# Expert tiles taken in pairs: late chunks of the second layer as products in the two row halves

## The chip, the cores and the metric

The kernel runs as one program on one core of a Trainium2 chip. The metric is device time in microseconds (us), the median of several executions, 1417.29 us before the change. All profile lines come from one profiled execution. TensorE (PE) does matrix products and transposes, VectorE (DVE) and ScalarE (ACT) work on elements, GpSimd (POOL) issues the indirect DMAs, SyncE (SP) the direct ones.

## The reference

The input x is 4 x 512 tokens of 256 features in float32. The block is: attention "a", a mixture of experts, attention "b", and the same mixture of experts again, each on a layernorm of x and added to x. The experts are what matters here:

```python
scores = jax.nn.softmax(xt @ Wg.T, axis=-1)                 # 16 experts
...
topi = jax.lax.top_k(masked, TOPK)[1]                       # 4 per token
weights = jnp.take_along_axis(scores, topi, axis=1) * ROUTE_SCALE
...
h = jax.nn.silu(jnp.einsum('td,eid->eti', xt, W1)) * jnp.einsum('td,eid->eti', xt, W3)
expert_out = jnp.einsum('eti,edi->etd', h, W2)              # 176 inner values
y = jnp.einsum('etd,te->td', expert_out, combine)
z = jax.nn.silu(xt @ Ws1.T) * (xt @ Ws3.T) @ Ws2.T          # shared expert
```

## The kernel before

The program is written engine by engine; instructions of an engine run in the order written, and semaphores (`wait_ge`, `then_inc`) join the engines. The stages follow each other: attention a, its output, experts "f", attention b, its output, experts "h". The two expert stages run the same code (`pe_ffn`, `act_ffn`, `dve_ffn`, `pool_ffn`, `sp_ffn_slots`).

**An expert stage.** The 2048 tokens choose four experts each, so 8192 token copies are sorted by expert into slots of a DRAM tensor `x_slots`, in at most `NJ` = 80 tiles of 128 rows, each tile of one expert. POOL writes the copies there with 64 indirect DMAs per stage (`scatter`, L525), each of 128 rows. SP reads the tiles back (`load`, L391) into a ring of `XR` = 8 buffers, after reading each tile's row from `first_row` (L394). A tile then goes through:

- `turn_in` (L1577): PE transposes the tile's two 128x128 chunks into PSUM (`t_ps` and `o_ps` in turn), and ACT copies them out as `xgT` (`tile_in`, L696).
- `first_layer` (L1587): two float32 products, 352 columns each, with the expert's W1 and W3; the expert's number is read from `tile_e` into a register (`expert`, L1582) and picks the weights. The result lies in one of two PSUM buffers `s_ps[:, j % 2]`.
- `silu` on ACT (L701) and `inner` on DVE (L1157), the product of the two halves, 176 columns, to `hs`. `hs` is padded with zeros to 256 columns.
- `turn_inner` (L1594): two transposes of `hs`, and `turned` on DVE (L1162), a copy of 256 columns to `hsT`.
- `second_layer` (L1600): two float32 products of 256 columns with the expert's W2. The second has 48 real rows and 80 rows of zeros (`w2` is padded on the host).
- `result` on DVE (L1169), a copy to the ring `yt` of 8, and `result_out` on POOL (L531), an indirect DMA to `y_tok`.

Each float32 product is recorded as two matmuls with a weight load each, each transpose as one. On DVE, `where` works out, once in four tiles and in three pieces, where the results of the next four tiles go (`dest`).

**Order.** PE runs, for tile j: `turn_in(j+2)`, `turn_inner(j)`, `first_layer(j+1)`, `expert(j+2)`, `second_layer(j)`. Ahead of the loop it does `turn_in` of tiles 0 and 1, two `expert` reads, and `first_layer(0)`. DVE runs `turned(j)`, a piece of `where`, `inner(j+1)`, `result(j)`.

**POOL and SP.** Of the 64 scatters, 44 are issued before the first result. POOL then waits for the result of tile 0, and goes on with `result_out(j)` and two more scatters for each of the first 8 tiles, one more for each later tile, until the last 4 are out; so 20 scatters stand behind `result_out(0)`. The tokens of the first ten blocks fill tiles 0 to 23 for certain, and SP may load those early; before it loads tile `EARLY` = 24 it waits at L403 for all scatters (`scat1`). SP works through its loads in order.

**After the tiles**, SP waits for all stores of results and reads `y_tok` back (L415), and DVE adds them into x (L990).

Of the kernel before, what the change touches and what calls it, by code (L numbers as in the profile page):

```python
# [58 lines left out]
XR = 8  # L59
EARLY_T = 10  # L60
# [22 lines left out]
def build(nc, ins, out):  # L83
    ctx = ExitStack()
    with ctx:
# [16 lines left out]
        arena = sb("arena", [P, max(o_p + RING * 1024, o_w + 3 * 512 + 2 * INTER, o_w + 2048)])  # L102
# [12 lines left out]
        xgT = arena[:, o_w:o_w + 512].rearrange("p (a c t) -> p a c t", a=2, c=CE)  # L115
        hs = arena[:, o_w + 512:o_w + 1024].rearrange("p (a i) -> p a i", a=2)
        hsT = arena[:, o_w + 1024:o_w + 1536].rearrange("p (a c t) -> p a c t", a=2, c=2)
        gate = arena[:, o_w + 1536:o_w + 1536 + 2 * INTER].rearrange("p (a i) -> p a i", a=2)
# [6 lines left out]
        w2 = arena2[:, :].rearrange("p (c e d) -> p c e d", c=2, e=NE)  # L125
        scratch = sb("scratch", [P, 3 * 320 + G * TB * 34 + T])
# [177 lines left out]
        def sp_move_maxima(sp, s, hp):  # L304

            sp.wait_ge(sm(s + "_m_evac"), hp + 1)
            h0 = 8 * (hp % 2)
            for par in range(2):
                r = 64 * par + KQ
                sp.dma_start(qT[r:r + 3, h0:h0 + 8, :], mT[24 * par:24 * par + 24, :]).then_inc(sm(s + "_m_rows"), 16)  # L310
# [33 lines left out]
        def sp_attn(sp, s):  # L344
# [20 lines left out]
            for n in range(SLOT_N - G):  # L365
                if n % 4 == 3:
                    sp_move_maxima(sp, s, (n + 1) // 4)
                sp.wait_ge(sm(s + "_st_done"), 5 * n + 5)
# [6 lines left out]
        def sp_ffn_weights(sp, f, attn):  # L375
# [7 lines left out]
            for c in range(CE):  # L383
                sp.dma_start(w13[:, c], ins["w13"][c * P:(c + 1) * P]).then_inc(sm(n + "e"), 16)
                sp.dma_start(w2[:, c], ins["w2"][:, c * P:(c + 1) * P, :].rearrange("e p d -> p e d"))\
                    .then_inc(sm(n + "e"), 16)

        def sp_ffn_slots(sp, f):
# [9 lines left out]
            for j in range(NJ):  # L398
# [5 lines left out]
                load(row_of(j), j % XR)  # L404

# [60 lines left out]
        def pool_m_split(pool, s, hp):  # L466
# [5 lines left out]
            pool.wait_ge(sm(s + "_m_done"), hp + 1)  # L472
# [3 lines left out]
            pool.tensor_tensor(ms[:, :, :, 2, :], rest, ms[:, :, :, 1, :], ALU.subtract).then_inc(sm(s + "_m_split"), 1)  # L476

        def pool_causal(pool, s, n, u):


            pool.wait_ge(sm(s + "_exp_done"), 5 * n + u + 1)
# [6 lines left out]
            else:  # L488
                p, pattern = p.rearrange("p (a c) -> p a c", a=4)[:, :, 0:P], [[0, 4], [1, P]]
            pool.affine_select(p, p, pattern, ALU.is_ge, 0.0, base=0, channel_multiplier=-1)\  # L490
                .then_inc(sm(s + "_masked"), 1)
# [147 lines left out]
        def act_ot(act, s, n):  # L639

            act.wait_ge(sm(s + "_p_free"), 5 * n + 5)
            act.activation(oT_sb[:], o_ps[:], ACT.Copy).then_inc(sm(s + "_ot_evac"), 1)

        def act_slot(act, s, n):
            for u in range(UNITS):
# [3 lines left out]
                act.wait_ge(sm(s + "_st_done"), U + 1)  # L649
                if U >= RING:  # L650
                    act.wait_ge(sm(s + "_p_free"), U + 1 - RING)
                act.activation(p_ring[:, U % RING, :], pair_ps[:, pair_at("T", n, u)].rearrange("p a c -> p (a c)"),  # L652
                               ACT.Exp, scale=SCALE).then_inc(sm(s + "_exp_done"), 1)
# [1051 lines left out]
```

## Time and profile before

| | |
|---|---|
| median of 3 runs | 1417.29 us (1415.76 to 1417.82) |
| profiled execution, device time | 1416.28 us |
| profiled execution, first to last instruction | 1414.5 us |
| PE busy | 1181.7 us, 84% |
| DVE busy | 941.1 us, 67% |
| POOL busy | 575.2 us, 41% |
| ACT busy | 549.4 us, 39% |
| mean granted clock of TensorE | 0.911 |

The page gives busy times by engine and by group of instructions. The chain of waits tells which work ended last at each moment; a timeline gives instructions in order of time, neighbours of one kind merged, with in brackets how long the engine had been idle and what released it. Windows give busy times for chosen stretches. A granted clock of 1.00 is 2.4 GHz, one of 0.50 is 1.2 GHz.

### The profile page before, as it was taken

What the parts mean: (1) busy time and instruction counts of PE and PEld (TensorE: products, weight loads), DVE (VectorE), ACT (ScalarE), POOL (GpSimd) and SP (SyncE); (2) the same over time, 40 slices, a digit from 0 to 9 for tenths busy, and PEclk for the clock granted to TensorE, in tenths of its full rate; (3) what the DMA queues carried; (4) which work ended last, traced back from release to release, by engine and by line L of the source; (5) the groups of instructions that cost most, each with busy time, mean ns of one, the idle gap of its engine ahead of it and who ended that gap; (6) DMA issues with size and microseconds to landing.
All of it is one profiled execution on the core that took longest, in us unless ns stands there. A gap on an engine that the chain in (4) does not pass through costs nothing.

```text
span 1414.5 us, 25464 instructions
## 1 busy us (share of the span) xinstructions
PE 1181.7 (84%) x8726; PEld 705.7 (50%) x8726; DVE 941.1 (67%) x2063; ACT 549.4 (39%) x907; POOL 575.2 (41%) x825
## 2 busy tenths in 40 slices
PE   3666999998799899999367799999868989999970
PEld 2332444442565577777233344444346557777750
DVE  4688989881863355555588799999466624555548
ACT  1112777779321122222121377777832112222210
POOL 1634444334007574333222445554610475633330
PEclk9676999999879899999688899999986999999995
DMA  4552333310812444332633422211061134533326
GB/s 135 160 148 84 120 108 118 117 37 2 317 34 107 125 149 137 110 109 90 250 111 111 149 58 59 59 54 54 3 253 61 62 116 141 157 102 114 104 89 267
DMA packets 109340, 161.96 MB, mean 114 GB/s; under 512 B 17632, under 2 KB 84000, under 8 KB 108704
## 3 DMA queue, kind: packets, MB, share of 16 engines
q1 hardware_dynamic: 92768, 117.89, 27.0%
q0 software_dynamic: 13824, 38.29, 7.3%
q10 hardware_dynamic: 2624, 4.16, 1.1%
q8 instruction: 73, 1.20, 0.4%
q14 instruction: 51, 0.42, 0.1%
HBM read 87.87 MB, written 68.49 MB: 111 GB/s over the span
## 4 chain that ended last, share of the span: by engine, by line
PE 57%; DVE 23%; ACT 6%; POOL 6%; issue 5%; DMA 3%; SPq 0%; ACTq 0%; POOLq 0%; DVEq 0%
PE pair_ps L1587 14%; PE pair_ps L1600 10%; PE o_ps L1389 9%; POOL x_slots L525 5%; DVE x_sb L990 4%; ACT arena L652 4%; DVE nm L885 4%; DVE bm L885 3%; PE pair_ps L1254 3%; PE pair_ps L1594 3%; PE t_ps L1415 2%; PE pair_ps L1339 2%; PE pair_ps L1319 2%; PE pair_ps L1344 2%; DVE bst L736 2%
## 5 line engine op out<-in xcount | busy, mean ns | idle before, releaser
L652 ACT ACTIVATE arena<-pair_ps 128x1024 f32<-128x1024 f32 x320 | 322.8, 1024 | 134.8 <-PE pair_ps L1314 79.0
L490 POOL TENSOR_SCALAR_AFFINE_SELECT arena<-arena 128x512 f32<-128x512 f32 (+1 forms) x320 | 174.1, 544 | 238.4 <-ACT arena L652 238.4
L885 DVE TENSOR_REDUCE nm<-pair_ps 128x2 f32<-128x1024 f32 (+1 forms) x192 | 232.7, 1222 | 34.7 <-PE pair_ps L1363 31.0
L531 POOL DMA_INDIRECT y_tok<-xnT,dest x160 | 153.4, 959 | 210.5 <-DVE xnT L1169 149.5
L1587 PE MATMUL pair_ps<-arena 128*128 x640 | 219.6, 467 | 1.8 <-ACT arena L696 1.8
L525 POOL DMA_INDIRECT x_slots<-y_sb,slot_i x128 | 123.1, 962 | 177.2 <-DVE slot_i L1077 138.1
L1389 PE MATMUL o_ps<-arena 128*9 128x512 f32 (+7 forms) x2048 | 176.3, 439 | 4.0 <-POOL arena L490 4.0
L1600 PE MATMUL pair_ps<-arena 128*128 x640 | 164.5, 380 | 1.2 <-DVE arena L1162 1.2
L885 DVE TENSOR_REDUCE bm<-pair_ps 128x8 f32<-128x1024 f32 x128 | 155.4, 1218 | 9.0 <-PE pair_ps L1363 5.6
L1157 DVE TENSOR_TENSOR arena<-arena,pair_ps 128x176 f32<-128x176 f32 x160 | 54.1, 338 | 159.5 <-ACT arena L701 159.5
L1600 PEld LDWEIGHTS pair_ps<-arena 128*128 128x128 f32 x640 | 120.2, 190 | 44.8 <-issue 11.9
L1587 PEld LDWEIGHTS pair_ps<-arena 128*128 128x128 f32 x640 | 111.0, 194 | 37.3 <-issue 4.3
L701 ACT ACTIVATE arena<-pair_ps 128x176 f32<-128x176 f32 x160 | 50.7, 317 | 172.7 <-PE pair_ps L1587 172.7
L1547 PE MATMUL pair_ps<-arena 128*128 128x512 f32 (+1 forms) x192 | 91.5, 624 | 0.0
L1363 PE MATMUL pair_ps<-c_b 64*128 64x128 bf16 (+1 forms) x1280 | 86.2, 213 | 0.0
L1169 DVE COPY xnT<-pair_ps 128x256 f32<-128x256 f32 x160 | 68.0, 425 | 25.2 <-PE pair_ps L1600 17.1
L1363 PEld LDWEIGHTS pair_ps<-c_b 64*128 64x128 bf16 x1280 | 61.9, 100 | 34.6 <-issue 6.0
L1339 PE MATMUL pair_ps<-arena 48*128 48x512 bf16 x256 | 52.1, 402 | 29.5 <-ACT arena L652 18.1
L1254 PE MATMUL pair_ps<-xnT,wqkv 128*128 128x512 f32 x112 | 64.3, 716 | 8.2 <-DVE arena L774 8.2
L1162 DVE COPY arena<-pair_ps 128x256 f32<-128x256 f32 x160 | 68.0, 425 | 3.6 <-PE pair_ps L1594 1.8
L1389 PEld LDWEIGHTS o_ps<-arena 128*9 128x9 f32 (+1 forms) x2048 | 38.9, 93 | 52.0 <-issue 30.2
L1314 PE MATMUL pair_ps<-arena 51*128 51x512 bf16 x256 | 51.0, 394 | 14.7 <-DVE bm L885 7.5
(203 smaller groups left out, 1729.4 us busy)
## 6 DMA issues: line engine op xcount, KB each, us to landing
arena<-x_slots SPq DMA_DIRECT2D x160, 132.0 KB, 2.4
arena<-y_tok SPq DMA_DIRECT2D x12, 1024.0 KB, 7.0
arena<-in_w SPq DMA_DIRECT2D x4, 2816.0 KB, 17.0
x_slots<-hw SPq DMA_DIRECT2D x20, 528.0 KB, 3.0
arena<-in_w SPq DMA_DIRECT2D x4, 2048.0 KB, 17.7
arena<-q_a SPq DMA_DIRECT2D x64, 96.0 KB
arena<-q_b SPq DMA_DIRECT2D x64, 96.0 KB
y_sb<-y_tok SPq DMA_DIRECT2D x4, 1024.0 KB, 13.9
```

The costliest lines, as they stand in the source:

```text
L490: pool.affine_select(p, p, pattern, ALU.is_ge, 0.0, base=0, channel_multiplier=-1)\
L525: pool.indirect_dma_start(x_slots, bass.IndirectOffsetOnAxis(ap=slot_i[:, t, k:k + 1], axis=0), y_sb[:, t, :], None).then_inc(sm("scat0" i ...
L531: pool.indirect_dma_start(y_tok, bass.IndirectOffsetOnAxis(ap=dest[:, j:j + 1], axis=0), yt[:, j % XR, :], None).then_inc(sm(f"store{j % X ...
L652: act.activation(p_ring[:, U % RING, :], pair_ps[:, pair_at("T", n, u)].rearrange("p a c -> p (a c)"), ACT.Exp, scale=SCALE).then_inc(sm(s ...
L885: dve.tensor_reduce(dst, src, X, ALU.max, negate=not 2 <= u < 4).then_inc(sm(s + "_max_done"), 1)
L1254: mm = pe.matmul(pair_ps[:, 0, i % 2], wqkv[:, c, i * P:(i + 1) * P], xnT2[:, b % 2, c, :], start=c == 0, stop=c == CE - 1)
L1339: pe.matmul(ps, q_of(g, h, KQ, 3 * P, T), k_of(s, g, h, KQ, 0, T), start=True, stop=False, skip_group_check=True)
L1363: mm = pe.matmul(blocks[:, :, 64 * half:64 * half + 64], mask_h[lo:lo + 64, half * P:half * P + P], ident_b[lo:lo + 64, lo:lo + 64].unsque ...
L1389: mm = pe.matmul(o_ps[32 * h:32 * h + vw, T - c:T], v_all[:, g, TB * b + j, v0:v0 + vw], p_ring[:, U % RING, a:a + c], start=j == 0, stop= ...
L1547: mm = pe.matmul(st_ps[0:m, k % 2, 512 * a:512 * a + 512], ws13[:, a, e, r:r + m], xnT_all[:, e, b * T:(b + 1) * T], start=e == 0, stop=e ...
L1587: mm = pe.matmul(s_ps[:, q % 2, 0:2 * INTER], xgT[:, q % 2, c, :], w13[:, c, ds(e, 1), :].rearrange("p a i -> p (a i)"), start=c == 0, sto ...
L1600: mm = pe.matmul(st_ps[:, q % 2, 512:512 + E], hsT[:, q % 2, c, :], w2[:, c, ds(e, 1), :].rearrange("p a d -> p (a d)"), start=c == 0, sto ...
```

## The change

Tiles are worked on in pairs p = (2p, 2p+1).

- PE turns the four chunks of a pair in one go (into all of `t_ps` or `o_ps`), and ACT copies them with one instruction of 512 columns (`pair_in`).
- `inner` writes the first 128 inner values of each tile to `hs1`; once per pair one DVE instruction writes the last 48 of both tiles to `hs2`, which has 64 columns for each. Three transposes take the place of four: `hs1` of both tiles, and `hs2`, whose transpose has tile 2p in rows 0 to 47 and tile 2p+1 in rows 64 to 111. `turned` copies 384 columns once per pair.
- `second_layer` does the two full products (128 rows) of the pair, then the two late ones of 48 rows: one in rows 0 to 47 for tile 2p, one in rows 64 to 111 for tile 2p+1, to different PSUM banks.
- `w2` isn't padded any more. The late rows for tile 2p+1 must lie in rows 64 to 111: SP loads them for each pair from DRAM into a ring of `WR` = 8 places (`late2`), behind the load of tile 2p+1, with a register read of its own. 40 more DMAs of 48 rows x 256 per stage; the initial load of the late chunk shrinks from 128 to 48 rows.
- PE's order for pair p: `turn_in(p+2)`, both `expert` reads for pair p+1, `turn_inner(p)`, both first layers of pair p+1, `second_layer(p)`. Ahead of the loop: `turn_in` of pairs 0 and 1, two reads, two first layers.
- The pieces of `where` come in every second pair.
- Elsewhere some semaphores of the two attention stages are joined into one with an offset (`t_...`), and one `hold` became a plain wait. No work is changed there.

```diff
+WR = 8
...
+        xgT = arena[:, o_w:o_w + 1024].rearrange("p (a h c t) -> p a h c t", a=2, h=2, c=CE)
+        hs = arena[:, o_w + 1024:o_w + 1408]
+        hs1 = hs[:, 0:256].rearrange("p (h i) -> p h i", h=2)
+        hs2 = hs[:, 256:384].rearrange("p (h i) -> p h i", h=2)
+        hsT = arena[:, o_w + 1408:o_w + 1792].rearrange("p (c t) -> p c t", c=3)
...
+        late2 = w2[64:64 + INTER - P, 1]
...
-                sp.dma_start(w2[:, c], ins["w2"][:, c * P:(c + 1) * P, :].rearrange("e p d -> p e d"))\
+                rows = min(P, INTER - c * P)
+                sp.dma_start(w2[0:rows, c], ins["w2"][:, c * P:c * P + rows, :].rearrange("e p d -> p e d"))\
                     .then_inc(sm(n + "e"), 16)
...
                 load(row_of(j), j % XR)
+                if j % 2 == 1:
+                    p = j // 2
+                    if p >= WR:
+                        sp.wait_ge(sm("e_y_mm"), 2 * (p - WR) + 2 + past(f, NJ))
+                    e = sp.value_load(tile_e[0:1, j:j + 1], min_val=0, max_val=NE - 1)
+                    sp.dma_start(late2[:, p % WR, :], ins["w2"][ds(e, 1), P:INTER, :].rearrange("a p d -> p (a d)"))\
+                        .then_inc(sm(f"wl{p % WR}"), 16)
...
-            dve.wait_ge(sm(s + "_s_done"), SPAIRS * m + u + 1)
+            dve.wait_ge(sm("t_s_done"), SPAIRS * m + u + 1 + ahead(s, SPAIRS * SLOT_N))
...
-            tile_in(0, 0)
-            tile_in(1, 1)
-            silu(0, 0)
-            for j in range(NJ):
-                if j + 2 < NJ:
-                    tile_in(j + 2, j + 2)
-                if j + 1 < NJ:
-                    silu(j + 1, j + 1)
+            pair_in(0)
+            pair_in(1)
+            silu(0)
+            silu(1)
+            for p in range(NJ // 2):
+                if p + 2 < NJ // 2:
+                    pair_in(p + 2)
+                if p + 1 < NJ // 2:
+                    silu(2 * p + 2)
+                    silu(2 * p + 3)
...
-            def inner(j, q):
+            def inner(j):
                 dve.wait_ge(sm("e_gate"), j + 1 + past(f, NJ))
-                dve.tensor_tensor(hs[:, q % 2, 0:INTER], gate[:, q % 2, :], s_ps[:, q % 2, INTER:2 * INTER], ALU.mult)\
+                dve.tensor_tensor(hs1[:, j % 2, :], gate[:, j % 2, 0:P], s_ps[:, j % 2, INTER:INTER + P], ALU.mult)\
                     .then_inc(sm("e_hs"), 1)
+                if j % 2 == 1:
+                    dve.tensor_tensor(hs2[:, :, 0:INTER - P], gate[:, :, P:INTER], s_ps[:, :, INTER + P:2 * INTER], ALU.mult)\
+                        .then_inc(sm("e_hs"), 1)
...
+            for p in range(NJ // 2):
+                more = p % 2 == 1 and p + 1 < NJ // 2
+                turned(p)
+                if more:
+                    where(p // 2 + 1, 0)
+                if p + 1 < NJ // 2:
+                    inner(2 * p + 2)
+                if more:
+                    where(p // 2 + 1, 1)
+                if p + 1 < NJ // 2:
+                    inner(2 * p + 3)
+                if more:
+                    where(p // 2 + 1, 2)
+                result(2 * p)
+                result(2 * p + 1)
...
+            def turn_inner(p):
+                for c in range(3):
+                    pe.wait_ge(sm("e_hs"), 3 * p + c + 1 + past(f, 3 * NJ // 2))
+                    mm = pe.transpose(st_ps[:, 0, c * P:(c + 1) * P], hs[:, c * P:(c + 1) * P], ident_f)
                 mm.then_inc(sm("e_h_tr"), 1)
...
+            def second_layer(p, e0, e1):
+                pe.wait_ge(sm("e_hT_ev"), p + 1 + past(f, NJ // 2))
+                k2 = INTER - P
+                for h, e in ((0, e0), (1, e1)):
+                    pe.matmul(st_ps[:, h, 512:512 + E], hsT[:, h, :], w2[:, 0, ds(e, 1), :].rearrange("p a d -> p (a d)"),
+                              start=True, stop=False, skip_group_check=True)
+                pe.wait_ge(sm(f"wl{p % WR}"), 16 * (p // WR + 1 + past(f, NJ // 2 // WR)))
+                pe.matmul(st_ps[:, 0, 512:512 + E], hsT[0:k2, 2, :], w2[0:k2, 1, ds(e0, 1), :].rearrange("p a d -> p (a d)"),
+                          start=False, stop=True, skip_group_check=True).then_inc(sm("e_y_mm"), 1)
+                pe.matmul(st_ps[:, 1, 512:512 + E], hsT[64:64 + k2, 2, :], late2[:, p % WR, :],
+                          start=False, stop=True, skip_group_check=True).then_inc(sm("e_y_mm"), 1)
...
+            turn_in(0)
+            turn_in(1)
+            e = {j: expert(j) for j in range(2)}
+            for j in range(2):
+                first_layer(j, e[j])
+            for p in range(NJ // 2):
+                if p + 2 < NJ // 2:
+                    turn_in(p + 2)
+                if p + 1 < NJ // 2:
+                    for j in (2 * p + 2, 2 * p + 3):
+                        e[j] = expert(j)
+                turn_inner(p)
+                if p + 1 < NJ // 2:
+                    for j in (2 * p + 2, 2 * p + 3):
+                        first_layer(j, e[j])
+                second_layer(p, e.pop(2 * p), e.pop(2 * p + 1))
```

## Rows read from the trace of the kernel before

**Rows 1.** The page: busy time of an engine, share of the span, instructions.
```profile
PE 1181.7 (84%) x8726; PEld 705.7 (50%) x8726; DVE 941.1 (67%) x2063; ACT 549.4 (39%) x907; POOL 575.2 (41%) x825
```
**Rows 2.** Windows, stage f: busy us by engine, granted clock, DMA share.
```profile
484.00:682.00 198.00, 197.28 (x948) 150.10 (x946) 104.45 (x333) 55.86 (x157) 94.61 (x99) 1.00 0.39 116
```
**Rows 3.** The chain of waits, 470 to 500: start us, us, what.
```profile
496.37 1.19 PE pair_ps L1587 x4
497.56 0.86 PE pair_ps L1600 x4
498.42 0.22 PE t_ps L1577 x2
498.64 0.22 PE pair_ps L1594 x2
```
**Rows 4.** Timeline, one tile: start us, us, engine, line, operation, tiles, [idle before].
```profile
486.03 0.42 DVE L1169 COPY xnT<-pair_ps 128x256 f32<-128x256 f32 x1 [0.18 <-PE pair_ps L1600]
...
487.45 1.03 PE L1600 MATMUL pair_ps<-arena 128*128 x4
487.65 0.32 ACT L701 ACTIVATE arena<-pair_ps 128x176 f32<-128x176 f32 x1 [1.02 <-PE pair_ps L1587]
488.07 0.34 DVE L1157 TENSOR_TENSOR arena<-arena,pair_ps 128x176 f32<-128x176 f32 x1 [0.89 <-ACT arena L701]
...
488.53 0.38 PE L1594 MATMUL pair_ps<-c_f,arena 128*128 128x128 f32 x2
```
**Rows 5.** Timeline in attention a: from whole rows to halves, and to four column parts.
```profile
302.11 0.27 PE L1415 MATMUL t_ps<-c_f,scratch 128*128 128x128 f32 x1
302.31 0.10 PEld L1319 LDWEIGHTS pair_ps<-arena 51*128 51x128 bf16 x2 [0.17 <-issue]
...
307.49 0.19 PE L1363 MATMUL pair_ps<-c_b 64*128 64x64 bf16 x2
307.61 0.62 PE L1389 MATMUL o_ps<-arena 128*9 128x256 f32 x8
...
307.83 0.40 PE L1389 MATMUL o_ps<-arena 128*9 128x256 f32 x4
```
**Rows 6.** Timeline, end of stage f: products after a wait and without one.
```profile
679.15 1.03 PE L1600 MATMUL pair_ps<-arena 128*128 x4
680.09 0.44 PE L1594 MATMUL pair_ps<-c_f,arena 128*128 128x128 f32 x2
681.13 1.13 PE L1600 MATMUL pair_ps<-arena 128*128 x4 [0.60 <-DVE arena L1162]
```
**Rows 7.** Instructions of line 1582 in PE's sequencer: duration ns min/median/max, first and last start.
```profile
L1582 PEldq TENSOR_LOAD <-tile_e x160: 297/432/728, 477.8 to 1364.3; - x160
L1582 PEldq FUSED_REGOPS  x160: 151/151/165, 478.4 to 1364.8; - x160
```
**Rows 8.** Timeline, start of stage f: loads by SP, and what waits for them.
```profile
475.67 0.34 SPq L391 DMA_DIRECT2D arena<-x_slots  x1
477.83 0.69 PE L1577 MATMUL o_ps<-c_f,arena 128*128 128x128 f32 x2 [0.40 <-DMA arena<-x_slots]
478.15 0.34 SPq L391 DMA_DIRECT2D arena<-x_slots  x1
479.47 2.71 PE L1587 MATMUL pair_ps<-arena 128*128 x4 [0.95 <-ACT arena L696]
480.32 0.17 DVE L1180 TENSOR_TENSOR where_k<-arena,slot_id 128x16 f32<-128x16 f32 x1 [6.59 <-DMA arena<-x_slots]
```
**Rows 9.** Windows from 473.90: granted clock 0.50 while the stage starts.
```profile
473.90:484.10 10.20, 5.63 (x14) 3.12 (x15) 1.59 (x7) 1.47 (x4) 2.25 (x3) 0.50 0.51 144
```
**Rows 10.** Timeline, POOL's indirect DMAs in stage f, and SP's load of tile 24.
```profile
487.22 0.96 POOL L531 DMA_INDIRECT y_tok<-xnT,dest  x1 [10.46 <-DVE xnT L1169]
...
526.41 0.96 POOL L525 DMA_INDIRECT x_slots<-y_sb,slot_i  x1 [0.30 <-issue]
529.67 0.34 SPq L391 DMA_DIRECT2D arena<-x_slots  x1
```

More of the change, by code:

```diff
@@ L639, in act_ot @@
         def act_ot(act, s, n):
-            act.wait_ge(sm(s + "_p_free"), 5 * n + 5)
-            act.activation(oT_sb[:], o_ps[:], ACT.Copy).then_inc(sm(s + "_ot_evac"), 1)
+            act.wait_ge(sm("t_p_free"), 5 * n + 5 + ahead(s, UNITS * SLOT_N))
+            act.activation(oT_sb[:], o_ps[:], ACT.Copy).then_inc(sm("t_ot_evac"), 1)
         def act_slot(act, s, n):
@@ L1191, in dve_ffn @@
                 where(0, piece)
-            inner(0, 0)
-            for j in range(NJ):
-                turned(j, j % 4)
-                if j // 4 + 1 < NJ // 4:
-                    where(j // 4 + 1, j % 4 - 1)
-                if j + 1 < NJ:
-                    inner(j + 1, (j + 1) % 4)
-                result(j)
+            inner(0)
+            inner(1)
+            for p in range(NJ // 2):
[13 more added lines that the diff above has]
+                result(2 * p + 1)
         @block.vector
@@ L1572, in pe_ffn, with turn_in @@
                     shared_in(k + 2)
-            def turn_in(j, q):
-                pe.wait_ge(sm(f"load{j % XR}"), 16 * (j // XR + 1 + past(f, LOADS)))
-                for c in range(CE):
-                    mm = pe.transpose((t_ps if q % 2 == 0 else o_ps)[:, c * P:(c + 1) * P],
-                                      xg[:, j % XR, c * P:(c + 1) * P], ident_f)
-                mm.then_inc(sm("e_x_tr"), 1)
+            def turn_in(p):
+                for j in (2 * p, 2 * p + 1):
+                    pe.wait_ge(sm(f"load{j % XR}"), 16 * (j // XR + 1 + past(f, LOADS)))
+                    for c in range(CE):
+                        at = (2 * (j % 2) + c) * P
+                        mm = pe.transpose((t_ps if p % 2 == 0 else o_ps)[:, at:at + P],
+                                          xg[:, j % XR, c * P:(c + 1) * P], ident_f)
+                    mm.then_inc(sm("e_x_tr"), 1)
@@ L1595, in turn_inner @@
                 mm.then_inc(sm("e_h_tr"), 1)
-            def second_layer(j, q, e):
-                pe.wait_ge(sm("e_hT_ev"), j + 1 + past(f, NJ))
-                for c in range(2):
-                    mm = pe.matmul(st_ps[:, q % 2, 512:512 + E], hsT[:, q % 2, c, :],
-                                   w2[:, c, ds(e, 1), :].rearrange("p a d -> p (a d)"), start=c == 0, stop=c == 1)
-                mm.then_inc(sm("e_y_mm"), 1)
+            def second_layer(p, e0, e1):
[9 more added lines that the diff above has]
+                          start=False, stop=True, skip_group_check=True).then_inc(sm("e_y_mm"), 1)
@@ L1604, in pe_ffn @@
             pe.wait_ge(sm(f + "_we"), 4 * 16)
             pe.wait_ge(sm("e_hs0"), 1 + past(f, 1))
-            turn_in(0, 0)
-            turn_in(1, 1)
-            e = {0: expert(0), 1: expert(1)}
-            first_layer(0, 0, e[0])
-            for j in range(NJ):
-                if j + 2 < NJ:
-                    turn_in(j + 2, j + 2)
-                turn_inner(j, j)
-                if j + 1 < NJ:
-                    first_layer(j + 1, j + 1, e[j + 1])
-                if j + 2 < NJ:
-                    e[j + 2] = expert(j + 2)
-                second_layer(j, j, e.pop(j))
+            turn_in(0)
@@ L1692 @@
         "w13": np.concatenate([n(L0_ffn_W1).transpose(2, 0, 1), n(L0_ffn_W3).transpose(2, 0, 1)], 2),
-        "w2": np.concatenate([n(L0_ffn_W2).transpose(0, 2, 1), np.zeros((NE, 2 * P - INTER, E), np.float32)], 1),
+        "w2": n(L0_ffn_W2).transpose(0, 2, 1),
         "ws1": n(L0_ffn_Ws1).T, "ws3": n(L0_ffn_Ws3).T, "ws2": n(L0_ffn_Ws2).T,
```

107 lines of the change are left out of this document (50 added, 57 removed).

## The prediction

> **What bounds the kernel now.** I read the busy times first [rows 1]: PE is busy for 84% of the span, the most of all engines, but that is an average over stages. So I took windows over an expert stage, the only part that the change alters. Stage f from 484 to 682 has PE busy 197.28 of 198.00 us, DVE 104.45, POOL 94.61, ACT 55.86 [rows 2]. PE is the bound there and hardly idle. The chain of waits says the same and gives the price of each step: four matmuls of a first layer 1.19 us, four of a second layer 0.86, two transposes 0.22, two more 0.22 [rows 3]. A tile costs 2.49 us, a pair 4.97. One matmul of a first layer is therefore 0.297, of a second 0.216, a transpose 0.109. The reader should see that ACT, DVE and PE hold a loop with little slack: silu starts at 487.65, `inner` ends at 488.41, and the transposes that need it start at 488.53 [rows 4].
>
> **What leaves PE's work.** Per pair one transpose of eight goes: 0.11. The four late matmuls cost 4 x 0.216 = 0.86 now. If the two row halves work at the same time, they take two steps of 0.216 = 0.43. The trace has no float32 products in row halves. The nearest row is L1389, float32 products in four column parts: eight matmuls begin and end within 0.62 us [rows 5], four start at 307.61 to 307.63 and four at 307.83, so each part does its first matmul beside the others, then its second. In row halves there are bf16 products, two that start together and take 0.34 as one. I take full overlap; the other bound is none, 0.86. The code order is first and second matmul of one half, then of the other, as in L1389.
>
> **What is added to PE's work.** Changing between whole rows and halves. In: the last whole-row transpose starts at 302.11 and streams 0.11, the first weights for a half load at 302.31, a gap of 0.09 to 0.10 though nothing was waited for. Out: the last half-row matmul starts at 307.49 with 0.03 of work, the next weights load at 307.61, a gap of 0.09 [rows 5]. Behind such a gap the weights aren't loaded ahead, and float32 weights cost more than bf16 ones: second-layer matmuls after a wait take 1.13 for four in place of 1.03, transposes 0.44 for two in place of 0.38 [rows 6]. So 0.10 + 0.10 in, 0.09 + 0.06 out: 0.35 per pair. The lower bound is nothing, if the chip sees the coming change early; the upper is 0.50, if the two halves load their first weights one after the other. The Trainium skill says in TensorEngine Tiling (Array Packing), Key Properties, that a change of tiling mode drains TensorE. The gaps in the rows agree with it and give it a size that the page lacks.
>
> A pair then costs PE 7 x 0.109 + 8 x 0.297 + 4 x 0.216 + 0.43 + 0.35 = 4.78, where it was 4.97: a gain of 0.19, a third of the 0.54 that the matmul count promises.
>
> **Does PE stay the bound?** Three transposes now wait for the pair's last `hs2`. After the first layers end, silu starts 0.20 later (the next matmul starts at 487.45, silu at 487.65), takes 0.32, and `inner` of 128 and `hs2` of 96 columns about 0.29 and 0.25 by DVE's 0.34 for 176 and 0.42 for 256 [rows 4], with hand-overs 1.15 in all. PE meanwhile does the second layers (1.30 and 0.35) and four transposes (0.44): 0.9 of slack. `turned` (about 0.56) has 2.37 of first layers over it. DVE's work per pair falls. The two `expert` reads now stand directly ahead of the waiting transposes in PE's stream, but behind 12 queued matmuls, and two take about 1.3 us together, one about 0.65 with its register work [rows 7]. Today one is hidden behind four matmuls. I cost them at nothing; without cover they would cost up to 0.9 per pair. The copies to ACT are bigger but have a pair's time. SP issues three DMAs per pair at about 1.2 each [rows 8] in 4.78 us: enough in the steady state. The smaller first load of `w2`, the shorter memset and the joined semaphores I cost at nothing, since the weights lie there before the tiles start.
>
> **The start of a stage.** The first layer of tile 0 now stands behind `turn_in` of pair 1, so behind tile 3 in place of tile 1, and SP has the late DMA of pair 0 ahead of tile 2. SP issued tile 1 at 475.67, tile 3 at 478.15, 1.24 per load; each lands 2.16 later (477.83, 480.32) and the first layer began 1.64 after tile 1 [rows 8]. Now: 478.15 + 1.24 + 2.17 + 1.64 = 483.2, where it was 479.47. The clock is at 0.50 then [rows 9], so two first layers end at about 487.8; 1.15 for the chain above and 3 transposes give 489.1, then first layers 2.37 and second layers 1.50: 493.0. Before, the same work was done at 489.9 (second layer of tile 1 at 488.31, first layer 3 and four transposes after it). Loss 3.1 per stage.
>
> **What is late next: the scatters.** POOL waits for the first result, then does 31 steps of 1.265 us to the last scatter, 487.22 to 526.41, and SP loads tile 24 3.3 later, at 529.67 [rows 10]. PE needs it today at 538.2 (20 tiles of 2.485 after 488.53 [rows 4]); it lands at 531.8, with 6.4 of slack. In the new kernel the first result starts at 493.2 and POOL at 494.4 (486.03 to 487.22 was 1.19), 7.2 later; tile 24 is loaded at 536.9, tile 25 at 538.1, landed at 540.2. PE reaches `turn_in` of that pair in iteration 10, at 493.0 + 9 x 4.78 = 536.0, so it finishes it at 540.3 in place of 536.4. **A hole of 3.9 us in each stage**, in which PE stands idle. After such idle time the granted clock falls: at the stage's start it was 0.50 for 10.2 us with PE busy 5.63 [rows 9], a price of 2.8. For a hole I take 2.2, bounds 0 and 2.8.
>
> **The end.** Both results of the last pair come together, and POOL's second indirect DMA follows one step of 1.26 after the first [rows 10]: a loss of 1.3. PE's own waits in the last tiles shrink by 0.6 (`turned` is waited for once).
>
> **The sum, per stage.** 39 pairs x 0.19 = -7.4; start +3.1; end +1.3 - 0.6; hole +3.9; clock +2.2. Sum +2.5, two stages +5.0. Against the profiled execution's 1416.28 us (span 1414.5 and 1.8 around it) this is 1421.3; its time is 1.0 below the median of the runs, 1417.29. I forecast 1421.
>
> **Rivals.**
> 1. *No hole* (the results or the loads run earlier than I reckon, or PE reaches pair 12 later). For it: 3.9 us hang on six steps added up. Against it: the three DMA steps are regular to 0.01. Per stage -3.6, so 1409. Chance 0.16.
> 2. *Cheap changes of mode.* With 0 to 0.2 in place of 0.35 a pair takes 4.43 to 4.63. The pairs before the hole give nothing, since the scatters set its end; 27 pairs follow: 8 to 19 less over both stages, 1402 to 1413. Against it: the gaps stood in every such place. Chance 0.12.
> 3. *Strict order.* Second matmul of the first half waits for its first, and all behind it waits: three steps of 0.216 in place of two. A pair is 5.00, the hole shrinks to 1.9; 1432. L1389 speaks against it: in strict order its eight would need five steps, 1.07, and took 0.62 [rows 5]. Chance 0.08. The Trainium skill, TensorE: Matmul & The Clock Gate, Part 3 (The mechanism), states strict first-in first-out for matmuls; with the code's order that is this rival, and the row disagrees.
> 4. *The halves don't overlap* (slower than before, clearly). Late products stay at 0.86, changes of mode come on top: a pair is 5.21. It makes the kernel slower once late products and mode changes together pass 0.87 per pair, for then 39 pairs don't pay for start and end. PE then comes to pair 12 at 540.3, so there is no hole. Per stage +13.3; 1443. For it: no float32 row half is in the trace. Chance 0.13.
> 5. *A larger hole or clock loss, or exposed `expert` reads*: 1426 to 1435 and beyond. Chance 0.09.
>
> **How the numbers follow.** The forecast has 0.42, with its own range 1414 to 1427 (clock 0 to 2.8, mode changes 0.30 to 0.42). The range of 8 in 10 reaches into rivals 1 and 2 below and to rival 3 and part of 5 above: 1408 to 1436. What this kernel's measurement can tell from no change is about 0.2%, 2.8 us. Faster by more (below 1414.5): rivals 1 and 2 and 0.04 of the forecast, 0.32. Within: 0.15 of the forecast, 0.15. Slower (over 1420.1): 0.53.
>
> **What would show it.** Right: late matmuls of a pair that start two by two, 0.22 apart; gaps near 0.2 before them and 0.15 after; pairs of 4.78 in the steady stretch; the first layer at 483; the last L525 near 533.6; PE idle before the transposes of tile 24 with a DMA as releaser, and a granted clock under 1.00 behind it. Wrong: four late matmuls in a row of 0.22 each (rival 4), gaps of 0.01 (rival 2), PE never idle near 536 (rival 1), or idle PE before `turn_inner` in every pair.

## The result, and the profile after

The changed kernel takes 1425.85 us (median of 10 runs, 1423.20 to 1427.61). The kernel before, measured beside it on the same chip, takes 1417.38 (10 runs, 1414.18 to 1418.97). The ratio is 1.0062, 95% interval 1.0051 to 1.0074: slower by 8.5 us. The profiled execution took 1425.52 us, with a span of 1423.5 and a mean granted clock of 0.901, where before had 1414.5 and 0.911.

The page of the changed kernel, its busy times, answers to [rows 1]:
```profile
PE 1175.3 (83%) x8646; PEld 662.8 (47%) x8646; DVE 916.5 (64%) x2063; ACT 536.4 (38%) x827; POOL 575.7 (40%) x825
```
PE does 6.4 us less work in a kernel that is 9 us longer. Windows of the changed kernel say where it stands idle (length, then busy us of PE, PEld, DVE, ACT and POOL, granted clock, DMA share). The first answers to [rows 2], the second is the steady stretch ahead of tile 24, the third and fourth are the low clock behind it:
```profile
484.00:682.00 198.00, 192.72 (x897) 128.61 (x897) 91.01 (x330) 48.62 (x120) 92.08 (x96) 0.97 0.41 126
490.00:536.00 46.00, 46.00 (x219) 31.05 (x220) 22.25 (x80) 11.80 (x30) 30.75 (x33) 1.00 0.47 147
539.90:543.30 3.40, 1.38 (x4) 0.58 (x5) 0.00 (x0) 0.60 (x1) 2.73 (x3) 0.50 0.53 176
543.30:546.70 3.40, 3.40 (x8) 2.38 (x9) 0.56 (x1) 0.12 (x2) 1.92 (x2) 0.50 0.65 211
```
PE is full and at full clock until 536. What then happens is in its timeline, with SP's load of tiles 24 and 25. The last line is a view of line 1610 between 541 and 543.5, the register reads of `expert` (durations in ns min/median/max, first and last start):
```profile
535.63 1.03 PE L1629 MATMUL pair_ps<-arena 128*128 x4
536.90 0.38 PE L1632 MATMUL pair_ps<-arena 48*128 x1
538.28 1.83 SPq L396 DMA_DIRECT2D arena<-x_slots  x2
540.75 0.69 PE L1605 MATMUL t_ps<-c_f,arena 128*128 128x128 f32 x2 [3.47 <-DMA arena<-x_slots]
541.98 0.69 PE L1605 MATMUL t_ps<-c_f,arena 128*128 128x128 f32 x2 [0.53 <-DMA arena<-x_slots]
543.30 0.90 PE L1622 MATMUL pair_ps<-c_f,arena 128*128 128x128 f32 x3 [0.64 <-issue]
543.99 3.87 PE L1615 MATMUL pair_ps<-arena 128*128 x8
...
L1610 PEldq TENSOR_LOAD <-tile_e x2: 298/300/302, 542.0 to 542.7; - x2
```
This is the hole. PE waits 3.47 us for tile 24 and 0.53 for tile 25, and then 0.64 for nothing that the profile shows. PE's sequencer does the two `expert` reads just then: one starts at 542.0, behind the transposes that wait for tile 25, and runs beside them; the other starts at 542.7 and is through, with its register work, at 543.25, so it is the one in those 0.64. Their cover of queued matmuls is gone, because PE has run dry. (This is read from the times; no run took the reads away.) The eight matmuls of the first layers take 3.87, since the granted clock is 0.50 until 546.7; in the pairs on either side they take 2.53. The steady pair, and the start and end of the stage:
```profile
548.65 0.48 PE L1632 MATMUL pair_ps<-arena 48*128 x1
548.66 0.48 PE L1634 MATMUL pair_ps<-arena 48*128 48x256 f32 x1
548.97 0.38 PE L1632 MATMUL pair_ps<-arena 48*128 x1
548.98 0.38 PE L1634 MATMUL pair_ps<-arena 48*128 48x256 f32 x1
549.29 0.66 PE L1605 MATMUL o_ps<-c_f,arena 128*128 128x128 f32 x4
549.78 0.49 PE L1622 MATMUL pair_ps<-c_f,arena 128*128 128x128 f32 x3
```
```profile
484.45 4.70 PE L1615 MATMUL pair_ps<-arena 128*128 x8 [0.94 <-ACT arena L708]
494.30 0.76 DVE L1186 COPY xnT<-pair_ps 128x256 f32<-128x256 f32 x2 [0.69 <-PE pair_ps L1634]
495.50 0.96 POOL L543 DMA_INDIRECT y_tok<-xnT,dest  x1 [17.45 <-DVE xnT L1186]
534.69 0.96 POOL L537 DMA_INDIRECT x_slots<-y_sb,slot_i  x1 [0.30 <-issue]
684.14 1.13 PE L1629 MATMUL pair_ps<-arena 128*128 x4 [0.91 <-DVE arena L1179]
685.93 0.76 DVE L1186 COPY xnT<-pair_ps 128x256 f32<-128x256 f32 x2 [1.93 <-PE pair_ps L1634]
688.38 0.96 POOL L543 DMA_INDIRECT y_tok<-xnT,dest  x1 [0.30 <-issue]
```
The two halves start their late matmuls within 0.01 us of each other. From result 32 to result 72 of the stage, 20 pairs, a pair takes 4.779; the same stretch of before has 4.972. (Where an expectation below says 4.76, the stretch was read up to result 76, whose pair has no transposes ahead of it any more; the steady pair is 4.78.) Against [rows 8] and [rows 10], with the load of tile 1 at 476.96 where it was at 475.67, the first layer starts 3.7 later, the first result 7.0, POOL's first store of a result 7.0 and the last scatter 7.0.

### The profile page after: what moved, and what is told of

The parts are those of the page before. It is cut to its first block, busy times and chain, and to the rows that moved or that the text cites. A ratio compares the mean times of both kernels' runs of the same rounds, so it can differ in the third digit from the quotient of the medians.

```text
span 1423.5 us, 25624 instructions
## 1 busy us (share of the span) xinstructions
PE 1175.3 (83%) x8646; PEld 662.8 (47%) x8646; DVE 916.5 (64%) x2063; ACT 536.4 (38%) x827; POOL 575.7 (40%) x825
## 4 chain that ended last, share of the span: by engine, by line
PE 52%; DVE 23%; POOL 7%; issue 6%; ACT 5%; DMA 5%; SPq 2%; ACTq 0%; POOLq 0%; DVEq 0%
PE pair_ps L1615 13%; PE o_ps L1415 8%; POOL x_slots L537 6%; PE pair_ps L1629 5%; DVE x_sb L1004 4%; DVE nm L899 4%; ACT arena L664 4%; PE pair_ps L1632 3%; DVE bm L899 3%; PE pair_ps L1280 2%; PE t_ps L1441 2%; PE pair_ps L1365 2%; PE pair_ps L1622 2%; PE pair_ps L1345 2%; PE pair_ps L1370 2%
## 5 line engine op out<-in xcount | busy, mean ns | idle before, releaser
L1615 PE MATMUL pair_ps<-arena 128*128 x640 | 210.1, 473 | 1.7 <-ACT arena L708 1.7
L1615 PEld LDWEIGHTS pair_ps<-arena 128*128 128x128 f32 x640 | 119.2, 196 | 56.3 <-issue 7.7
L1171 DVE TENSOR_TENSOR arena<-arena,pair_ps 128x128 f32<-128x128 f32 x160 | 46.1, 288 | 140.4 <-ACT arena L713 140.4
L1186 DVE COPY xnT<-pair_ps 128x256 f32<-128x256 f32 x160 | 60.6, 420 | 51.5 <-PE pair_ps L1634 51.5
L1629 PE MATMUL pair_ps<-arena 128*128 x320 | 82.3, 380 | 1.8 <-DVE arena L1179 1.8
L1629 PEld LDWEIGHTS pair_ps<-arena 128*128 128x128 f32 x320 | 60.6, 190 | 22.9 <-issue 2.3
L1179 DVE COPY arena<-pair_ps 128x384 f32<-128x384 f32 x80 | 44.6, 557 | 25.4 <-PE pair_ps L1622 25.3
## 6 DMA issues: line engine op xcount, KB each, us to landing
y_sb<-y_tok SPq DMA_DIRECT2D x4, 1024.0 KB, 14.1
```

The source lines that it names most:

```text
L1615: mm = pe.matmul(s_ps[:, j % 2, 0:2 * INTER], xgT[:, j // 2 % 2, j % 2, c, :], w13[:, c, ds(e, 1), :].rearrange("p a i -> p (a i)"), start ...
L1629: pe.matmul(st_ps[:, h, 512:512 + E], hsT[:, h, :], w2[:, 0, ds(e, 1), :].rearrange("p a d -> p (a d)"), start=True, stop=False, skip_grou ...
```

## The experiments

The theory after the result: the pairs cost what the prediction said, and the wait for the scatters (the hole, with the fall of the clock behind it) takes more than that back. The rivals were that the loss lies in the mode changes, in the late DMAs, or in the late start. The expectations call the kernel before and after by those words. Each run's ratio is to the kernel before, measured beside it on the same chip; that kernel's median was 1417.83 (e1, e2, e5, e6), 1417.8 (e3, e4, e7, e8) and 1417.01 (e9, e10). Differences between medians of different groups are across chips and good to a microsecond or two, as the intervals are; stage times from the traces are finer.

### All scatters ahead of the first result

```diff
             pool.wait_ge(sm("e_slots"), 2 + past(f, 2))
-            n = EARLY_T * TOPK + 4
+            n = NT * TOPK
```


> The changed kernel, with all 64 scatters of a stage issued by POOL ahead of the first result. Theory (the hole before tile 24 is made by the 20 scatters that stand behind the first result): the last scatter starts near 502 in stage f in place of 534.7, PE isn't idle before the transposes of tile 24, the granted clock stays at 1.00 there, and the hole (4.75 us), the exposed reads of the expert numbers (0.84) and the half clock (1.9) go in both stages: 15 us less than the changed kernel, 1411, and a pair stays at 4.76. Rival (the hole comes from the order of the loads or from the late DMAs): PE idle near 537 stays, 1425.

Measured 1411.78, ratio 0.9953 [0.9940, 0.9967]. Windows of this kernel, over stage f and over the place of the hole:
```profile
484.00:682.00 198.00, 193.59 (x912) 129.32 (x912) 93.21 (x337) 49.87 (x120) 90.84 (x96) 0.98 0.41 125
531.00:547.00 16.00, 16.00 (x78) 10.72 (x78) 7.93 (x31) 4.01 (x10) 6.62 (x7) 1.00 0.46 136
```
PE has no idle time and full clock where the hole was. From the first result to result 22 stage f takes 52.57 us, where the changed kernel takes 59.87; in stage h it is 52.57 and 60.44. So hole and clock cost 7.3 and 7.9. The medians are 14.1 apart; by the traces the first result comes 0.6 and 0.4 later after SP's first load here, which makes up for most of the rest. POOL's timeline shows what gives way: the first stores of results now wait for the scatters, and PE has no idle time for it.
```profile
502.50 0.96 POOL L537 DMA_INDIRECT x_slots<-y_sb,slot_i  x1 [0.30 <-issue]
503.77 0.96 POOL L543 DMA_INDIRECT y_tok<-xnT,dest  x1 [0.30 <-issue]
```

### The same move in the kernel before

The same edit on the kernel before.

> The kernel before, with the same move of the scatters. Theory (there tile 24 lands 6.4 us before PE needs it, so its scatters cost nothing): no change, 1417, within 1.5 us. Rival (early scatters help or harm by themselves, by DMA traffic or by delayed results): 3 us or more either way, and the gain of the same move on the changed kernel isn't due to the hole alone.

Measured 1417.27, ratio 1.0003 [0.9993, 1.0013]: no difference. So the scatters bound nothing before, and e1 against this run is the change without its hole: -5.5 us.

### The late products in whole rows

```diff
-                pe.matmul(st_ps[:, 1, 512:512 + E], hsT[64:64 + k2, 2, :], late2[:, p % WR, :],
+                pe.matmul(st_ps[:, 1, 512:512 + E], hsT[:, 2, :], w2[:, 1, ds(e1, 1), :].rearrange("p a d -> p (a d)"),
```
with the first late product likewise on 128 rows, `w2` padded again, and no late DMAs. The late product of each second tile takes the first tile's inner values; the work of TensorE is complete.

> The changed kernel with both late products of a pair in whole rows (128, weights padded with zeros) and without the late DMAs; the late product of each second tile takes wrong inner values, nothing is left out on TensorE. Theory (a pair pays about 0.35 for two changes between whole rows and halves, and overlap saves 0.43): a pair costs 4.87 in place of 4.76, the first layer starts 1.2 us earlier for want of the late DMA; in sum 2 us more per stage, 1430. Rival (the changes of mode cost nothing, the halves save all of 0.43): 11 us more per stage, 1447. Rival (the changes cost more than the overlap saves): faster than the changed kernel.

Measured 1426.81, ratio 1.0060 [1.0046, 1.0073]. A steady pair takes 4.860. PE's timeline:
```profile
605.02 0.59 PE L1623 MATMUL pair_ps<-arena 128*128 x2
605.46 0.59 PE L1625 MATMUL pair_ps<-arena 128*128 x2
605.89 0.60 PE L1597 MATMUL o_ps<-c_f,arena 128*128 128x128 f32 x4
```
The starts are two matmuls of 0.216 apart, and the next transposes follow with no gap. The row halves save 0.43 on the late products but only 4.860 - 4.779 = 0.08 in the pair, so the mode changes cost 0.35 per pair. The kernel as a whole is no faster or slower than the changed one: it starts sooner (16.6 from SP's first load to the first result, where the changed kernel takes 18.6), since there are no late DMAs, and its slower pairs come later to the hole, which has 3.50 and 4.39 us of idle time in stages f and h where the changed kernel has 4.64 and 5.07.

### The two late products one after the other

```diff
-                pe.matmul(st_ps[:, 1, 512:512 + E], hsT[64:64 + k2, 2, :], late2[:, p % WR, :],
+                pe.matmul(st_ps[:, 1, 512:512 + E], hsT[0:k2, 2, :], w2[0:k2, 1, ds(e1, 1), :].rearrange("p a d -> p (a d)"),
```
Here too the second tile's late product takes the first tile's inner values.

> The changed kernel with both late products of a pair in the same half of the rows (0 to 47), so that they can't overlap; the second tile's late product takes the first tile's inner values, all work and all DMAs are still there. Theory (the overlap is complete and worth 0.43 a pair): four late matmuls 0.216 apart, a pair 5.19; the hole shrinks from 4.75 to about 1 as PE comes later to tile 24; 10 to 12 us more per stage, 1446 to 1450. Rival (the overlap is worth little because something else bounds the pair): under 5 us more per stage.

Measured 1448.92, ratio 1.0210 [1.0194, 1.0225]. PE's timeline:
```profile
604.92 1.03 PE L1629 MATMUL pair_ps<-arena 128*128 x4
605.87 0.70 PE L1632 MATMUL pair_ps<-arena 48*128 x2
606.41 0.59 PE L1634 MATMUL pair_ps<-arena 48*128 x2
606.93 0.66 PE L1605 MATMUL t_ps<-c_f,arena 128*128 128x128 f32 x4
```
From the first late matmul to the next transposes it is 1.06 us, in the changed kernel 549.29 - 548.65 = 0.64: the halves save 0.42, two matmuls of four, and that is full overlap. The pair is 5.204, where rival 4 had 5.21. Rival 4 also had no hole, for 1443. The trace still has one: in stage f 0.90 us of idle time behind the transposes of tiles 24 and 25, where the reads stand, in stage h 0.57 for tile 25 and 1.19 behind it, each stage with 3.4 us of low clock. From the first result to result 22 that makes 3.0 and 3.7 us more than 11 pairs of 5.204, and most of the way from 1443 to 1448.9.

### The late DMAs out of the first loads' way

On e1: the late weights of pair p are loaded behind tile 2p+5 in place of tile 2p+1.

```diff
                 load(row_of(j), j % XR)
-                if j % 2 == 1:
-                    p = j // 2
...
+                if j % 2 == 1 and j >= 5:
+                    late_load((j - 5) // 2)
+            for p in range(NJ // 2 - 2, NJ // 2):
+                late_load(p)
```


> The kernel with the scatters first, and each late DMA two pairs further back in SP's order (the first one behind the load of tile 5). Theory (at a stage's start the first layer waits for tile 3, and one late DMA of 1.24 us stands ahead of it): the first layer starts 1.2 us earlier after the first load in both stages, the steady pair stays at 4.76; 2.4 us less than with the scatters first alone, 1409.4. Rival (the late DMA at the start is hidden by something else, such as the value reads): no change, 1411.8.

Measured 1409.19, ratio 0.9939 [0.9926, 0.9953]: 2.6 us less than e1. From SP's first load to the first layer it takes 7.7 us in stage f, in e1 8.9.

### The first layers as early as before

On e3: TensorE's and ScalarE's lines ahead of the loop in the order of the kernel before.

```diff
             turn_in(0)
-            turn_in(1)
             e = {j: expert(j) for j in range(2)}
             for j in range(2):
                 first_layer(j, e[j])
+            turn_in(1)
```


> As the last one, and TensorE turns pair 1 behind the first layers of pair 0, as ScalarE copies it. Theory (the start lost 3.7 us because the first layer waits for tile 3 in place of tile 1): the first layer starts 5.0 us after the first load, as in the kernel before, in place of 8.9; 3.9 us less per stage than with the scatters first alone, 1404. Rival (something else is late then, such as the half clock, which lasts as long as before and takes back what the earlier start gives): 1 to 2 us less per stage.

Measured 1405.32, ratio 0.9911 [0.9896, 0.9927]: the first layer 5.2 after SP's first load. The first layer is 3.8 earlier than in e1 in stage f, the first result 3.1 (16.0 after SP's first load, where e1 has 19.1), and each stage is 3 us shorter: less than the 3.9 expected, more than the rival's 1 to 2.

### The early start alone

e4 with the scatters back where the change has them (`n = EARLY_T * TOPK + 4`).

> The start of the last one, but the scatters as in the changed kernel (20 of them behind the first result). Theory (the hole before tile 24 follows the first result one for one): the first result comes 3.9 to 4.5 us earlier, the last scatter too, and of the hole of 4.75 us 0.5 to 1 is left in each stage, with no fall of the clock; 1406 to 1409. Rival (the hole has a length of its own): the hole stays at 4 to 5 us, 1417 to 1419.

Measured 1419.01, ratio 1.0010 [1.0001, 1.0019]. This missed the theory, by 10 us and more, and the rival's 1417 to 1419 holds: the hole did not shrink. PE's timeline:
```profile
534.52 0.38 PE L1638 MATMUL pair_ps<-arena 48*128 48x256 f32 x1
538.05 0.69 PE L1609 MATMUL t_ps<-c_f,arena 128*128 128x128 f32 x2 [3.15 <-DMA arena<-x_slots]
539.45 0.69 PE L1609 MATMUL t_ps<-c_f,arena 128*128 128x128 f32 x2 [0.71 <-DMA arena<-x_slots]
540.99 0.90 PE L1626 MATMUL pair_ps<-c_f,arena 128*128 128x128 f32 x3 [0.85 <-issue]
```
An earlier first result moves both sides of the wait. POOL's 31 steps count from the first result, and so do PE's pairs. What decides is the distance on each side: the transposes of tile 25 start 47.5 us after the first result (539.45 - 491.92), and PE asks for tile 24 nine pairs, 43.0 us, after it (538.05 - 3.15 - 491.92). Before, PE asked 52.4 us after it: it turned tile 24 at 538.40, 21 tiles after the first result at 486.03. On POOL's and SP's side the distance to the load of tile 24 hardly moved, 43.6 before and 43.7 here. So the slack was not lost because the stage starts late. It was lost on PE's side: because each tile takes 0.1 less, 2 us in all, and for the rest, by this reading, because a pair's first result comes late in its work and PE turns tiles up to four ahead instead of two.

### The transposes behind the first layers

To test that reading, on the changed kernel (the `expert` reads and ScalarE's copies of the turned tiles move with the transposes):

```diff
-                if p + 2 < NJ // 2:
-                    turn_in(p + 2)
...
                     for j in (2 * p + 2, 2 * p + 3):
                         first_layer(j, e[j])
+                if p + 2 < NJ // 2:
+                    turn_in(p + 2)
+                    for j in (2 * p + 4, 2 * p + 5):
+                        e[j] = expert(j)
                 second_layer(p, e.pop(2 * p), e.pop(2 * p + 1))
```


> Edit, on the changed kernel with its scatters where they were: the transposes of the tiles of pair p+2 stand behind the first layers of pair p+1 on TensorE instead of ahead of them, and the expert reads for pair p+2 right behind those transposes; ScalarE's copies of the turned tiles follow its two silus instead of leading them. The number of instructions is unchanged. Theory (the hole is the distance from the first result to TensorE's request for tile 24, 9 pairs of 4.76 us, against POOL's 31 steps of 1.265 us and the landing): TensorE asks for tile 24 later by the first layers of one pair, 2.4 us and their wait, while the first result comes some 0.4 us later with the reads behind it; so the hole falls from 4.75 us to about 2.0 to 2.7 per stage, the fall of the clock may go with it, and the time is 1417.5 to 1421. Rival (the place of the transposes doesn't matter, since the first layers of tile 24 wait for the same rows anyway): 1425 to 1426. The pair stays at 4.76 us in both.

Measured 1422.91, ratio 1.0036 [1.0022, 1.0050], below the rival's value and 1.9 above the theory's. PE's timeline:
```profile
538.33 2.53 PE L1615 MATMUL pair_ps<-arena 128*128 x8
541.47 0.44 PE L1605 MATMUL t_ps<-c_f,arena 128*128 128x128 f32 x2 [0.61 <-DMA arena<-x_slots]
542.68 0.44 PE L1605 MATMUL t_ps<-c_f,arena 128*128 128x128 f32 x2 [0.78 <-DMA arena<-x_slots]
544.08 1.56 PE L1629 MATMUL pair_ps<-arena 128*128 x4 [0.96 <-issue]
```
and two windows of the same kernel:
```profile
541.20:544.60 3.40, 1.40 (x6) 0.89 (x7) 0.45 (x2) 0.61 (x2) 2.48 (x4) 1.00 0.56 168
544.60:548.00 3.40, 3.40 (x11) 1.84 (x10) 1.09 (x3) 0.00 (x0) 1.58 (x2) 0.51 0.55 173
```
The idle time is 0.61 + 0.78 + 0.96 = 2.35 in stage f (2.98 in stage h), where the changed kernel has 4.64 (5.07): that part came about as expected, so the distance does set the hole. Of it the first result, 0.6 later, takes back a quarter. And the clock gives back little: from the first result to result 22 it takes 57.23, which is 4.66 more than without a hole; 2.31 of that is not idle time, where the changed kernel has 7.30 - 4.64 = 2.66. The low clock lasts 3.4 us in place of 6.8, but all 3.40 are busy, while the first half of the changed kernel's low stretch was mostly idle (1.38 of 3.40). The low clock took its price from the busy time in it: half of the 4.78 busy us there is 2.4, half of the 3.40 here is 1.7. What the other 0.3 and 0.6 are is open.

### Fewer mode changes

On e4: the late products of two pairs stand together, so that there is one round trip of mode changes in two pairs; `hsT` is doubled and results come in fours.

```diff
-                second_layer(p, e.pop(2 * p), e.pop(2 * p + 1))
+                second_layer(p, e[2 * p], e.pop(2 * p + 1))
+                if p % 2 == 1:
+                    late_products(p, (e.pop(2 * p - 2), e.pop(2 * p)))
```


> As the kernel with the start as before and the scatters first, and the late products of two pairs are made together, after the full products of the second, so that TensorE changes between whole rows and halves twice in two pairs in place of four times; four results are copied together. Theory (each way to the halves and back costs 0.35): a pair costs 4.58 in place of 4.76, 7 us less per stage; the last four results leave POOL one after the other, 2.5 us more at each end; 1395. Rival (the longer distance from product to result makes VectorE or POOL late): idle TensorE before the transposes of inner values and no gain, 1404 or more.

Measured 1396.59, ratio 0.9854 [0.9839, 0.9869]. Two steady pairs take 9.208, so one takes 4.604 and gives 4.779 - 4.604 = 0.175: half a round trip of 0.35, as it should. PE's timeline over the late products of two pairs, with the lines of the second half shown only for the first matmul:
```profile
603.84 1.03 PE L1635 MATMUL pair_ps<-arena 128*128 x4
604.80 0.48 PE L1643 MATMUL pair_ps<-arena 48*128 x1
604.80 0.48 PE L1646 MATMUL pair_ps<-arena 48*128 48x256 f32 x1
...
605.12 0.38 PE L1643 MATMUL pair_ps<-arena 48*128 x1
605.34 0.38 PE L1643 MATMUL pair_ps<-arena 48*128 x1
605.55 0.38 PE L1643 MATMUL pair_ps<-arena 48*128 x1
605.86 0.65 PE L1611 MATMUL t_ps<-c_f,arena 128*128 128x128 f32 x4
606.36 0.49 PE L1628 MATMUL pair_ps<-c_f,arena 128*128 128x128 f32 x3
```
Here the round trip can be read off. Four full matmuls before it take 0.96 and not 0.86 (drain, 0.09 to 0.10); the first late matmul is 0.32 from the second, where the next two are 0.22 and 0.21 (weights, 0.10); the last takes 0.31 to the transposes (drain, 0.10), and four transposes 0.50 and not 0.44 (weights, 0.06). That is the split that the prediction had.

### The last pairs alone

On e7: the last two pairs of a stage keep their late products to themselves, with results in twos.

```diff
-                if p % 2 == 1:
-                    late_products(p, (e.pop(2 * p - 2), e.pop(2 * p)))
+                if p >= NJ // 2 - 2:
+                    late_products([(p, e.pop(2 * p))])
+                elif p % 2 == 1:
+                    late_products([(p - 1, e.pop(2 * p - 2)), (p, e.pop(2 * p))])
```


> Edit, on the kernel that groups the late products of two pairs: the last two pairs of each stage keep theirs apart, pair by pair, with results in twos. Theory (POOL's result copies and the transfers behind them end the stage, so that results in fours at the end cost as much as the group delays them): POOL's last results come 2.5 us earlier per stage, less one round trip of mode changes of 0.35 us; about 1392. Rival (what ends the stage is the last pair's own chain, which is the same in both): no change, 1396 to 1397.

Measured 1391.81, ratio 0.9824 [0.9809, 0.9838]. From SP's first load to POOL's last DMA the stages take 195.5 and 196.2, in e7 197.6 and 198.1: 2.1 and 1.9 less. POOL's stores of results end the stage, and in stage f they are now 1.265 apart without a pause from 661.99 to 670.83. This version is faster than both kernels.

## Why the prediction was right, and where it was not

The forecast was 1421, range 1408 to 1436, slower as the likeliest sign. The measured 1425.85 is in the range and the sign is right. The sum had +5.0, where the two spans differ by 9.0 (the medians by 8.5): it was short by 4 us. Which wait would take the gain, where and how often, was right; why that wait lost its slack was not, and the size of the hole was too small. Point by point:

- **The pair.** Forecast 4.78, measured 4.779 against 4.972: right. Its two doubtful terms were each settled by a run: full overlap of the halves (e6: 0.42 of 0.43), and mode changes of 0.35 (e5: 0.35, e7: 2 x 0.175). Rivals 2 and 4 fell with them. Over 39 pairs this is -7.5 per stage, forecast -7.4.
- **Rival 3, strict order.** The second matmuls of both halves start together at 548.97 and 548.98, 0.32 after the first ones. The second matmul of the first half does not hold the other half back. (With pairs of 5.00, a hole of 1.9 and the clock still at 2.2 the sum's terms give 1434, not 1432.) So the Trainium skill's sentence on strict first-in first-out for matmuls (TensorE: Matmul & The Clock Gate, Part 3, The mechanism) does not hold for the two matmuls recorded of each float32 product; the two products as wholes still start and end in the order of the code, 0.01 apart.
- **The start.** Forecast 3.1. The work that before had done by 489.93 is done at 494.11 (the last late matmul's 0.22 after 493.89), of which 1.27 is the later start of the stage: 2.9. The first layer came 3.7 after its old place, as forecast. That this was the late DMAs and the order ahead of the loop is shown by e3 and e4: 2.6 and 3.9 of the time of both stages.
- **The hole.** Forecast 3.9 and clock 2.2, 6.1 together; measured 7.3 and 7.9 by e1, of which 4.64 and 5.07 are idle time. This is the step that failed in size, at three of its parts. In stage f tile 24 was loaded 0.3 later after the first result than reckoned and tile 25 1.48 after tile 24, not 1.2, so that its transposes start 47.7 after the first result in place of 47.0. (In stage h the two loads are 1.16 apart, but POOL stands 1.07 idle behind its first store where it has 0.30 elsewhere, and the load of tile 24 comes 0.4 later still.) The `expert` reads, costed at nothing because 12 matmuls are queued ahead of them, stood open for 0.64 (0.68 in stage h), since in the hole nothing is queued. I had named that price (up to 0.9 without cover) but not that the hole itself takes the cover away. The transposes at half clock are the rest. The clock itself was near: beside the idle time the holes cost 2.7 and 2.8, where 2.2 was forecast.
- **The reason of the hole.** I put it down to a first result 7.2 us later. That number was right (7.0), and the hole was there; but e8 moved the first result 2.7 us forward and left the hole as it was. The cause is the distance between first result and tile 24, counted on POOL's side and on PE's, as e8 and e9 show. The hole came out near all the same because the sum had moved both sides, POOL's chain and PE's pairs, from the new first result; the reason given for it had only the one.
- **The end.** +1.3 for the last store: 1.26 (2.64 from PE's last matmul to POOL's last DMA, where it was 1.38). The -0.6 of shorter waits did not come: before, PE waited 0.60 in the last tile, and its weight load 0.32 ahead of that; now PE waits 0.91 at once. The pair waits for one copy in place of one per tile, but this copy has 384 columns.
- **The sum, stage f.** -7.5 + 2.9 + 7.3 + 1.3 = +4.0; less 0.4 that before itself lost between its first result and result 22 (55.06, where 11 pairs of 4.972 are 54.69), +3.6. Measured from SP's first load to POOL's last DMA: 209.0 before, 212.6 after, so 3.6. In stage h, with a hole of 7.9 and no such loss in before, it is 4.3. Forecast was 2.5; hole and clock add 1.2 and the waits at the end 0.6, while the pairs (0.1), the start (0.2) and before's own loss (0.4) take off 0.7. (The forecast of 1421 was counted from the profiled execution, which lay 1.0 below the median of its runs.) Rival 1 fell with the hole, and the exposed reads of rival 5 came true in part.
- **Ahead of the stages.** SP's first load of stage f stands at 475.74, before at 474.47. In all ten kernels with the change's attention stages it lies between 475.29 and 476.29, in the two with the old ones at 474.47 and 474.82. So something in what the change does ahead of the stages, the joined semaphores or the loads of weights, costs about 1 us that I had not looked for; which it is was not tried on its own. e5 loads `w2` padded as before and stands at 476.29, which speaks against that load. With 7.96 in the stages, and -0.2 between and behind them, the 1.27 of the two profiled executions makes the 9.0 of the two spans.

The tally by experiments on the chip: the change without hole gives 5.5 us (e1 against e2), the hole costs 14.1 (e1), the slow start 6.5 (e4 against e1) to 6.8 (e8), across chips. The gain of the matmuls is real, and a wait elsewhere, which had slack before, ate it.

## What to carry to other kernels

When work is taken in larger groups, look for every wait that counts from the first result of the stage, and compare both sides of it in distances from that result; an earlier start moves both and leaves the wait as it was, while issuing the waited-for work first (one constant here) took away the whole hole. Work that is free because something is queued ahead of it (register reads) costs again exactly where the queue runs dry, so add its price to every hole (0.64 to 1.19 us here, by the times of the reads). A change of tiling mode that is paid once per group should have as large a group as the buffers allow, except at the end of a stage, where results in large groups delay the last store.

## What the runs showed of the hardware

- Float32 products in two row halves overlap fully: four matmuls in two steps, the halves starting 0.01 us apart (0.42 of 0.43 us saved, e6 against the changed kernel). A round trip from whole rows to halves and back costs 0.35 us (e5, e7). The Trainium skill, TensorEngine Tiling (Array Packing), Key Properties, has that a change of mode drains TensorE, without a size; the gaps of 0.10 us on either side in e7's timeline agree.
- The granted clock fell from 1.00 to 0.50 at 539.85, 2.6 us into the wait for tile 24, and stayed there for 6.8 us. In e9 it fell later, at 544.6, when PE had been idle for 2.35 us in three pieces and was busy again for 0.6, and stayed for 3.4; in stage f of e6 it fell at 543.3, with only 0.90 us of idle time behind four transposes, and stayed for 3.4. Its length did not set its price: beside their idle time the holes of the changed kernel and of e9 cost 2.66 and 2.31 us in stage f, with 4.8 and 3.4 us of busy time at the low clock. The dearest, in stage h of e5, had 6.0 busy us at the low clock and cost 3.6.
